# Thirteen hand-written orders of a fused four-layer attention kernel, laid anew

## Chip, cores and metric

One core of one Trainium2 chip runs the whole program. The metric is device time in microseconds (us) of one execution, as the median of the runs shown.

## What is computed

The input is 8 images of 16x16 tokens with 192 channels. Six parts follow one another, each with a residual: (1) windowed attention (14x14 windows, 12 heads of 16, relative positions) and an MLP of 768 with gelu; (2) attention over the 256 tokens of an image with relative positions, behind a group norm over the whole image; (3) causal attention over 512 tokens as written in the reference (two images a sequence), behind a layer norm; (4) a mixture of 8 experts, the best 2 of 8 a token, 512 hidden units with silu; (5) plain attention; (6) a last attention with an MLP, whose tokens are routed by rank to 4 nested channel widths. Cut to what matters:

```
x = L0_conv(x)                      # windows, relative positions, MLP
x = x + L1_conv(group_norm(x))      # relative positions
t = t + L2_attn(layer_norm(t))      # causal
t = t + L2_ffn(layer_norm(t))       # 8 experts, top 2
t = t + L3_attn(layer_norm(t))
t = t + L3_ffn(layer_norm(t))       # attention and MLP side by side
```

All products are f32 on TensorE.

## The kernel before, in words

**Two phases and a middle.** Four turns (`TURNS`), each with two images (`im` 0 and 1), do the layers L0, L1, L2 (first phase). A loop over 39 tiles of 128 tokens does the experts, with its order in `TILE_ORDER`. Four turns of a second phase do L3 and L4 (the last attention with its MLP, whose products are the `hidden` steps).

**One attention of one image** is a string of pieces. Every engine plays the same string, each its own part of each piece (`play`, line 205 on):

- `S` number k (`scores`): TensorE makes the scores of one unit (two heads) as rows of queries, and in the same piece those of an older unit the other way round. VectorE takes the maximum of the first (`row_max`, line 1672, or 1664, 1669 and 1670 for the padded and the causal layer); ScalarE takes exp of the second (line 1164). The next `S` writes its front scores to the same PSUM banks, so it waits for the maximum of this one.
- `T` number s (`shift`): TensorE transposes the maxima of a quad of four heads (line 659) when they are there, and VectorE adds them to the queries (line 1685). The turned scores of that quad need it.
- `V` number s (`values`): probabilities times values, once exp has run.
- `W` (`warm`): one product of the identity with itself, 256 columns, into a bank that nobody reads (`fill`, through the helper `mm` at line 542). It is called an unread product or a fill below. Each shows as two records in the trace.
- `c`, `n`, `h`: one step of a side job, which is a generator on each engine. `c` carries the image attended before through its tail and into the next layer (back-transposes at line 987, division at 1581, flips at 717, projection, norm, new q, k and v); `n` prepares the next image or turn (`first_a`, `first_b`; its transposes are at 794 and 933); `h` is the MLP of the last layer. A step that comes too late in a string is simply called later, and a step behind the generator's end does nothing.

The order is the program order of every engine at once: nothing overtakes, and a piece that waits holds all that stands behind it on its engine. The semaphores between the engines come from the pieces themselves, so the strings change no wait, only what stands where.

**Strings.** `START_A` is played once. A first-phase turn (`round_a`) plays `WITH_A1_L0`, `WITH_A1_L1`, `WITH_A2` twice (line 111 on; for L1 with image 1 and L2 with image 0), `WITH_A3_L2`, and in all turns but the last `WITH_A3_L0`. The second phase plays `PLAIN` once and then, a turn (`round_b`), `WITH_B1_NEXT`, `WITH_B1_HIDDEN`, `WITH_B2_HIDDEN` and, but for the last turn, `WITH_B2_NEXT`.

**The start of a second-phase turn** is the place with most VectorE work in a row: the last `c` of `WITH_B2_NEXT` brings the output of the turn before (lines 2131 and 2137), and the first `n` of `WITH_B1_NEXT`, which stands ahead of its `S0`, adds the experts' rows to the next turn's residual (line 2033) and takes its moments (1735, 1739, 1742). Only then comes the maximum of `S0`, for which `S1` waits.

Of the kernel before, what the change touches and what calls it, by code (L numbers as in the profile page):

```python
# [51 lines left out]
TILES = 2 * B * NTOK // 128 + E2 - 1  # L52
# [49 lines left out]
L1 = Attn("l1", HD ** -0.5, rel=HH, merge=True)  # L102
L2 = Attn("l2", HD ** -0.5, causal=True, merge=True)
# [7 lines left out]
PAIRS = 6  # L111


START_A = "SnSnSnTnSnSnSnTSnSVSnSTSnSVSnV"
WITH_A1_L0 = "SScWcScTcScWWScScTccScSVcScScWTWcWcSccSVScccVccc"
WITH_A1_L1 = "ScScTWSccSTWcWScVTcccScccScVcWcVWcccccccc"
WITH_A2 = "ScSTcWSccTSWcWSVcTSccScVcV"
WITH_A3_L2 = "ScScTWSccTSWcnVScWTcWnSWcnSVnnnnVnnWnn"
WITH_A3_L0 = "SccScSWTcSWWnWcSWncScTcnSnSnSnSVSTnnSnSVnnV"
PLAIN = "SnSnWTSnWSWTSWSVTSWSVSWV"  # L120
WITH_B1_NEXT = "nSncSncTSncnWnScWTScSVTcSncSVScnVcnWcc"
WITH_B1_HIDDEN = "nScnhSchTSchWhScWTScSVTcSncWSVScnVcnWcc"
WITH_B2_HIDDEN = "SchShTShcWhScTScSVTScSVScV"
WITH_B2_NEXT = "ScnSnTSncWnScTScSVTScSVScV"
FIRST_HOPS = 6
ROWS_A = 8
TILE_ORDER = "ccPcMcMcMcMcMcM" + "rM" * 7 + "M" * (TILES - 15) + "nnMM"


class Signals:  # L130
# [8 lines left out]
class Port:  # L139
# [16 lines left out]
    def next(self, name, n=1):  # L156

        self.seen[name] += n
        return self.s.sem[name], self.rounds * self.s.per[name] + self.seen[name]
# [60 lines left out]
def start_a(q, run, jobs):  # L220

    first, a1, a2, a3 = jobs
    for _ in first(q, 0):
        pass
    run(q, L0, 0, START_A, n=first(q, 1))


def round_a(q, run, jobs, more):

    first, a1, a2, a3 = jobs  # L230
    run(q, L0, 1, WITH_A1_L0, c=a1(q, 0))
    run(q, L1, 0, WITH_A1_L1, c=a1(q, 1))
    run(q, L1, 1, WITH_A2, c=a2(q, 0))
    run(q, L2, 0, WITH_A2, c=a2(q, 1))
    run(q, L2, 1, WITH_A3_L2, c=a3(q, 0), n=first(q, 0) if more else None)
    if more:
        run(q, L0, 0, WITH_A3_L0, c=a3(q, 1), n=first(q, 1))


def start_b(q, run, jobs, ahead=None):  # L240
# [5 lines left out]
    for _ in range(FIRST_HOPS):  # L246
        next(started[1], None)
    run(q, L3, 0, PLAIN, n=started[1])


def tiles(plan, begin, tile, **sides):

    k = 0
    for piece in plan:
        if piece == "P":
            begin()
        elif piece == "M":
            tile(k)
            k += 1
        elif sides[piece] is not None:  # L260
            next(sides[piece], None)
    assert k == TILES


def round_b(q, run, jobs, more):

    first, hidden, b1, b2 = jobs
    ahead = [first(q, im) if more else None for im in range(IMGS)]
    run(q, L3, 1, WITH_B1_NEXT, c=b1(q, 0), n=ahead[0])
    run(q, L4, 0, WITH_B1_HIDDEN, c=b1(q, 1), n=ahead[1], h=hidden(q, 0))  # L270
    run(q, L4, 1, WITH_B2_HIDDEN, c=b2(q, 0), h=hidden(q, 1))
    if more:
        run(q, L3, 0, WITH_B2_NEXT, c=b2(q, 1), n=ahead[1])
    else:
# [26 lines left out]
def program(nc, a, out, per):  # L301

    with ExitStack() as ctx:
# [236 lines left out]
        def _(pe):  # L540
# [369 lines left out]
            def chain_a3(q, im):  # L910

                yield from back(q, im, "after qkv" if im == 0 or q.turn < TURNS - 1 else None)
                yield from project(q, L2, im)
                yield from normed(q)
                flip(q, xl[:, q.turn * TT:(q.turn + 1) * TT, :], im)
                yield
                yield from gate_logits(q, rout[:, :, 0:E2], im)
                pe.wait_ge(*q.next("gate_in"))
                yield
# [145 lines left out]
            for t in range(TURNS - 1):  # L1065
                q.stage(t, t + 1)
                round_a(q, run, jobs, True)
            q.stage(TURNS - 1)
            round_a(q, run, jobs, False)

            def route():

                yield
                yield
                ranks(LATE, ALL, 2)
                yield
# [47 lines left out]

            tiles(TILE_ORDER, begin, tile, c=chain_a3(q, 1), r=route(), n=None)

# [14 lines left out]
        def _(act):  # L1141
# [153 lines left out]
            def chain_a3(q, im):  # L1295

                yield
                keep_xt(q, im)
                yield
                yield  # L1300
                yield
                yield
                keep_xt(q, im)
                yield
                yield from gate_exp(q, im)
                yield
# [68 lines left out]
            for t in range(TURNS - 1):  # L1375
                q.stage(t, t + 1)
                round_a(q, run, jobs, True)
# [3 lines left out]
            def keep(k):  # L1381
                if k == FIRST:
                    act.wait_ge(tabled, 2)
                place = act.value_load(table[0:1, 0, k:k + 1], min_val=0, max_val=(PLACES * E2 + E2 - 2) * 128)
                act.wait_ge(y_ready, k + 1)
                act.dma_start(placed_rows[bass.ds(place, 128), :], yst[:, k % 4, :]).then_inc(tile_out[k % 4], 16)
# [12 lines left out]

            tiles(TILE_ORDER, begin, tile, c=chain_a3(q, 1), r=None, n=None)  # L1400
            keep(TILES - 2)
# [139 lines left out]
        def _(dve):  # L1541
# [470 lines left out]
            def chain_a3(q, im):  # L2012
                divide(q)
                yield
                yield
                yield from later_norm(q, im, True)
                yield
                yield
                q.passed("turned", 2)
                r = probabilities(q, E2, im)  # L2020
                dve.tensor_tensor(pall[:, bass.ds(q.turn * TT + 2 * im, 2), :], ge[:, 2 * im:2 * im + 2, :], r,
                                  ALU.mult).then_inc(*q.adds("turn_end"))
                yield
                yield
# [151 lines left out]
            def route():  # L2176

                dve.wait_ge(sa.sem["turn_end"], TURNS * IMGS)
                choosing = choose(LATE, ALL, 2)
                next(choosing)  # L2180
                next(choosing)
                yield
                for _ in choosing:
                    pass
                yield
                read_ranks(LATE, ALL, 2)
                place(LATE, ALL)
                yield
                yield from second_table()
                yield  # L2190
                after(dve.tensor_scalar(imp[:, :], rrun[:, :], 1.0, 0.01, ALU.add, ALU.add))
                after(dve.reciprocal(rrun[:, :], imp[:, :]))
                after(dve.tensor_tensor(picked[:, :, :, :], picks[:, :, :, :],
                                        pall[:, :, :].unsqueeze(1).to_broadcast([128, 2, ALL, E2]), ALU.mult))
                weighed = picked.rearrange("p k i e -> p (k i) e")
                after(dve.tensor_tensor(weighed, weighed, rrun[:, :].unsqueeze(1).to_broadcast([128, 2 * ALL, E2]),
                                        ALU.mult))
                after(dve.tensor_reduce(share[:, 0:2, :].rearrange("p k i -> p (k i)"), weighed, AX.X, ALU.add))
                after(dve.tensor_tensor(share[:, 2, :], share[:, 0, :], share[:, 1, :], ALU.add))
                after(dve.reciprocal(share[:, 2, :], share[:, 2, :]))  # L2200
                after(dve.tensor_tensor(share[:, 0:2, :], share[:, 0:2, :],
                                        share[:, 2, :].unsqueeze(1).to_broadcast([128, 2, ALL]), ALU.mult))
# [20 lines left out]
            def norms():  # L2223

                for im in range(IMGS):
                    for _ in range(2):
                        next(begun[im])
                        yield
# [3 lines left out]
            normed_rows = norms()  # L2232
            tiles(TILE_ORDER, begin, tile, c=chain_a3(q, 1), r=route(), n=normed_rows)
            q = qb
# [182 lines left out]
```

## Time and profile before

| | |
|---|---|
| median of 3 runs | 1676.34 us (1671.5 to 1676.39) |
| the profiled execution | 1663.46 us |
| its span | 1661.7 us |
| TensorE busy | 1526.3 us, 92% |
| VectorE busy | 769.5 us, 46% |
| ScalarE busy | 531.2 us, 32% |
| mean granted TensorE clock | 0.98 |
| unread products in the trace | 392 records, two each |

Shares of the span are averages over stages with different limits. A stage is taken below from the first record of its `S0` to that of the next string. `S1e` means the end of piece `S1`. A clock of 1.00 is 2.4 GHz and one of 0.50 is 1.2 GHz.

### The profile page before, as it was taken

How to read it: one execution, taken by the hardware profiler on the slowest of the kernel's cores; microseconds unless marked ns; L12 is line 12 of the kernel's file. 1: busy time of each engine (PE TensorE's matmuls, PEld its weight loads, DVE VectorE, ACT ScalarE, POOL GpSimd, SP SyncE). 2: the span in 40 equal slices, each digit the busy share in tenths (PEclk: the TensorE clock that was granted, in tenths of full speed). 3: DMA queues.
4: the chain of work that ended last, by engine and by line, in shares of the span. 5: the costliest groups of instructions: out<-in, count | busy, mean ns of one | idle time of the engine just before them, and what ended most of it. 6: DMA issues, size and time to landing. Idle time of an engine off the chain costs nothing.

```text
span 1661.7 us, 36718 instructions
## 1 busy us (share of the span) xinstructions
PE 1526.3 (92%) x16006; PEld 1164.4 (70%) x16006; DVE 769.5 (46%) x1918; ACT 531.2 (32%) x820; POOL 152.9 (9%) x189
## 2 busy tenths in 40 slices
PE   6899999899999899999999999998899999999898
PEld 4577767677677677676777689975666666666566
DVE  4243445434445344364444533126644654554553
ACT  1223233233332232323333331123442343343342
POOL 1000000000000000010022101040110120000000
PEclk9899999999999999999999999999998999899999
DMA  9500000000000000000000447640000000000000
GB/s 305 226 1 2 2 1 2 2 2 1 1 2 2 2 2 2 1 2 2 2 21 25 139 127 219 181 129 1 1 20 10 2 20 11 1 1 1 11 1 10
DMA packets 28706, 61.92 MB, mean 37 GB/s; under 512 B 4473, under 2 KB 20828, under 8 KB 26915
## 3 DMA queue, kind: packets, MB, share of 16 engines
q1 hardware_dynamic: 19860, 49.45, 9.4%
q0 software_dynamic: 3072, 6.30, 1.3%
q10 hardware_dynamic: 5616, 3.84, 0.7%
q8 instruction: 127, 2.08, 0.5%
q14 instruction: 31, 0.25, 0.1%
HBM read 37.74 MB, written 21.82 MB: 36 GB/s over the span
## 4 chain that ended last, share of the span: by engine, by line
PE 76%; DVE 15%; ACT 4%; issue 2%; DMA 1%; SPq 1%; POOL 1%; ACTq 0%; DVEq 0%; POOLq 0%
PE ps L542 65%; DVE neg L1672 7%; ACT ring L1164 2%; PE ps L659 2%; PE ps L717 2%; PE ps L772 1%; PE ps L614 1%; DVE neg L1670 1%; PE ps L602 1%; PE ps L573 1%; PE ps L987 1%; DVE neg L1669 1%; DVE qm L1685 1%; DVE att L1581 1%; DVE moms L1735 1%
## 5 line engine op out<-in xcount | busy, mean ns | idle before, releaser
L1164 ACT ACTIVATE ring<-ps 128x1024 f32<-128x1024 f32 (+1 forms) x240 | 232.9, 981 | 361.0 <-PE ps L542 301.7
L1672 DVE TENSOR_REDUCE neg<-ps 128x4 f32<-128x1024 f32 x192 | 234.8, 1224 | 225.1 <-PE ps L542 225.1
L542 PE MATMUL ps<-kz,qt 32*128 32x256 f32 x1152 | 160.3, 402 | 28.2 <-DVE neg L1672 12.9
L542 PE MATMUL ps<-qm,kz 32*128 32x256 f32 x1152 | 159.9, 403 | 2.0 <-ACT ring L1164 1.1
L542 PEld LDWEIGHTS ps<-kz,qt 32*128 32x128 f32 x1152 | 90.0, 185 | 66.4 <-DVE neg L1672 31.2
L542 PE MATMUL ps<-ident 128*128 128x256 f32 x392 | 124.4, 415 | 9.9 <-DMA lw<-in_lw 9.3
L1443 POOL TENSOR_TENSOR rstds<-ves,nhalf 128x2 f32<-128x2 f32 x56 | 39.5, 706 | 998.2 <-DVE ves L1742 998.2
L542 PE MATMUL ps<-rw,relt 32*128 32x256 f32 (+1 forms) x864 | 118.0, 373 | 0.7 <-ACT xt L1207 0.7
L542 PE MATMUL ps<-ring,v 128*32 128x256 f32 (+1 forms) x1536 | 102.1, 376 | 7.0 <-ACT ring L1164 7.0
L542 PEld LDWEIGHTS ps<-qm,kz 32*128 32x128 f32 x1152 | 88.9, 185 | 22.0 <-issue 11.2
L542 PE MATMUL ps<-xt,lw 97*128 97x256 f32 x416 | 100.9, 394 | 2.8 <-DVE xp L1783 1.4
L542 PE MATMUL ps<-relt,rw 32*128 32x256 f32 x768 | 96.0, 374 | 0.0
L542 PEld LDWEIGHTS ps<-xt,lw 97*128 97x128 f32 x416 | 77.7, 194 | 21.3 <-issue 3.8
L1207 ACT ACTIVATE xt<-ps 97x512 f32<-97x512 f32 x72 | 42.9, 596 | 138.7 <-PE ps L717 138.6
L542 PEld LDWEIGHTS ps<-rw,relt 32*128 32x128 f32 (+1 forms) x864 | 81.0, 188 | 8.3 <-issue 4.0
L542 PEld LDWEIGHTS ps<-ident 128*128 128x128 f32 x392 | 66.9, 200 | 25.2 <-DMA lw<-in_lw 9.2
L542 PE MATMUL ps<-ring,rw 96*128 96x128 f32 x624 | 76.2, 275 | 0.4 <-DVE ring L2208 0.4
L542 PEld LDWEIGHTS ps<-ring,rw 96*128 96x128 f32 x624 | 72.8, 192 | 0.7 <-issue 0.6
L659 PE MATMUL ps<-ident,neg 128*128 128x128 f32 x240 | 50.9, 294 | 23.0 <-DVE neg L1672 14.2
L542 PE MATMUL ps<-lw 32*128 32x256 f32 x384 | 56.2, 411 | 12.9 <-DVE neg L1672 9.7
L542 PEld LDWEIGHTS ps<-ring,v 128*32 128x32 f32 x1536 | 39.4, 110 | 40.6 <-issue 13.1
L542 PEld LDWEIGHTS ps<-relt,rw 32*128 32x128 f32 x768 | 62.4, 186 | 2.7
(285 smaller groups left out, 2624.5 us busy)
## 6 DMA issues: line engine op xcount, KB each, us to landing
rw<-in_moe SPq DMA_DIRECT2D x39, 384.0 KB, 3.6
rows_by_expert<-late SPq DMA_DIRECT2D x8, 1536.0 KB, 21.3
rw<-rows_by_expert SPq DMA_DIRECT2D x39, 96.0 KB, 3.1
rows_by_expert<-zone ACTq DMA_DIRECT2D x39, 96.0 KB, 3.6
lw<-in_moe SPq DMA_DIRECT2D x1, 1920.0 KB, 8.1
out<-xall SPq DMA_DIRECT2D x4, 384.0 KB, 2.7
lw<-in_lw SPq DMA_DIRECT2D x2, 720.0 KB
fc<-in_fc SPq DMA_DIRECT2D x2, 576.0 KB
```

Of the source, the lines that this page charges most:

```text
L542: return pe.matmul(o, w, m, start=start, stop=stop)
L573: last = pe.matmul(ps[:, b + j, half * 128:half * 256 + 128], qb[r, im, l.rows_of[s], hs], kb[r, im, s, 0:128 + 128 * half], start=False, ...
L602: last = pe.matmul(ps[:, b + j, half * NTOK:NTOK + half * 128], kb[r, im, s, hs], qm[r, s, half * 128:NTOK], start=False, stop=True, skip_ ...
L614: pe.matmul(o, w[:, :], m[:, :].unsqueeze(1).to_broadcast([128, 2, 128]), start=True, stop=False, skip_group_check=True)
L659: last = pe.transpose(ps[:, 5, half * 128:half * 128 + 128], neg[:, l.noted[s], half, :], ident[:, :])
L717: last = pe.transpose(ps[0:CH + 1, 6 + c, i * 128:(i + 1) * 128], z[:, 2 * im + i, c * CH:c * CH + CH + 1], ident[:, :])
L772: last = pe.matmul(o[r, :, k, :], rwt[:, at % l.rel, r], qi[:, :, at, :], start=k == 0, stop=True, skip_group_check=True)
L987: last = pe.transpose(ps[:, 6 + i, s * 128:(s + 1) * 128], ou[:, s, i * 128:(i + 1) * 128], ident[:, :])
L1164: act.activation(dst, src, ACT.Exp).then_inc(*q.adds("exp_done"))
L1207: act.activation(xt[:, :, im * NTOK:(im + 1) * NTOK], ps[0:CH + 1, 6:8, 0:NTOK], ACT.Copy)\
L1443: pool.tensor_tensor(rstds2[:, part, i2], ves[:, part, i2], nhalf[:, 0:2], ALU.pow)\
L1672: ins = dve.tensor_reduce(at, ps[:, b:b + 2, :].rearrange("p j (f k) -> p j f k", f=2), AX.X, ALU.max, negate=True)
```

## The change

It lays the thirteen strings anew. `WITH_A2` becomes `WITH_A2_L1` and `WITH_A2_L2`, one for each of its two uses. No string has another number of `S`, `T`, `V`, `c`, `n`, `h`, `r` or `M`; only their order and the number of `W` differ. Counted from the strings, `W` goes from 0 to 3 in `START_A`, and in a whole first-phase turn from 28 (6, 5, 3, 3, 6, 5) to 18 (8, 2, 0, 1, 5, 2), from 23 to 16 in the last; in the second phase it stays at 6 in `PLAIN`, goes from 3 to 5 in `WITH_B1_NEXT`, stays at 4 in `WITH_B1_HIDDEN`, goes from 1 to 0 in `WITH_B2_HIDDEN` and stays at 1 in `WITH_B2_NEXT`.

```diff
-START_A = "SnSnSnTnSnSnSnTSnSVSnSTSnSVSnV"
-WITH_A1_L0 = "SScWcScTcScWWScScTccScSVcScScWTWcWcSccSVScccVccc"
-WITH_A1_L1 = "ScScTWSccSTWcWScVTcccScccScVcWcVWcccccccc"
-WITH_A2 = "ScSTcWSccTSWcWSVcTSccScVcV"
-WITH_A3_L2 = "ScScTWSccTSWcnVScWTcWnSWcnSVnnnnVnnWnn"
-WITH_A3_L0 = "SccScSWTcSWWnWcSWncScTcnSnSnSnSVSTnnSnSVnnV"
-PLAIN = "SnSnWTSnWSWTSWSVTSWSVSWV"
-WITH_B1_NEXT = "nSncSncTSncnWnScWTScSVTcSncSVScnVcnWcc"
-WITH_B1_HIDDEN = "nScnhSchTSchWhScWTScSVTcSncWSVScnVcnWcc"
-WITH_B2_HIDDEN = "SchShTShcWhScTScSVTScSVScV"
-WITH_B2_NEXT = "ScnSnTSncWnScTScSVTScSVScV"
+START_A = "SWWnSnSnTnWSnSnSnTSnSVSSnSTSnVnSV"
+WITH_A1_L0 = "SScWcScTWcSWcScScTccScScVScWcWWTWccWScSVScccVcccc"
+WITH_A1_L1 = "ScSWTcSccTScScVTccccSccScVccWVcccccccc"
+WITH_A2_L1 = "ScSTcSccTScSVcTSccSccVV"
+WITH_A2_L2 = "ScScTcScTSWcSVcTScSccVVc"
+WITH_A3_L2 = "ScSWTcSccTScnVScWTcnSWWcnSVnnWnnnVnnn"
+WITH_A3_L0 = "SccScSTcWSWncSncScTcnSnSnSnSVSnTnSnnSnVV"
+PLAIN = "nSWnnSTSSWWTSWSVTSWSVSWV"
+WITH_B1_NEXT = "nScnWSnTncScnWnScWTScSVTcSnSVScncVWncWcc"
+WITH_B1_HIDDEN = "nSchncShSTchWWhSTcScSVWTcSWcnSVScnVccnc"
+WITH_B2_HIDDEN = "SchShSThchScTScSVTScSVScV"
+WITH_B2_NEXT = "ScSnTSncnScSTcSnVTScSVcSWV"
...
-TILE_ORDER = "ccPcMcMcMcMcMcM" + "rM" * 7 + "M" * (TILES - 15) + "nnMM"
+TILE_ORDER = "ccPccMMcMcMcrMrMrMrMMMrMrMrMcMMMMMMMMMMMMMMMMMMMMMMMnMMnM"
...
-    run(q, L1, 1, WITH_A2, c=a2(q, 0))
-    run(q, L2, 0, WITH_A2, c=a2(q, 1))
+    run(q, L1, 1, WITH_A2_L1, c=a2(q, 0))
+    run(q, L2, 0, WITH_A2_L2, c=a2(q, 1))
```

## Rows read from the trace of the kernel before

**Rows 1.** The page: busy time of TensorE, and the chain by engine and line.

```profile
PE 1526.3 (92%) x16006; PEld 1164.4 (70%) x16006; DVE 769.5 (46%) x1918; ACT 531.2 (32%) x820; POOL 152.9 (9%) x189
...
PE ps L542 65%; DVE neg L1672 7%; ACT ring L1164 2%; PE ps L659 2%; PE ps L717 2%; PE ps L772 1%; PE ps L614 1%; DVE neg L1670 1%; PE ps L602 1%; PE ps L573 1%; PE ps L987 1%; DVE neg L1669 1%; DVE qm L1685 1%; DVE att L1581 1%; DVE moms L1
```

**Rows 2.** Windows: both `WITH_A2` stages; from:to, length, each engine's busy time, clock, DMA.

```profile
415.74:444.46 28.72, 27.45 (x300) 20.65 (x299) 11.97 (x20) 9.49 (x13) 0.70 (x1) 1.00 0.00 1
444.46:468.12 23.66, 22.36 (x231) 16.54 (x227) 10.57 (x26) 8.60 (x14) 0.70 (x1) 1.00 0.01 1
```

**Rows 3.** Timeline, first `WITH_A2`, S3 to S4: start, us, engine, line, [idle before].

```profile
428.43 1.13 PE L542 MATMUL ps<-ident 128*128 128x256 f32 x4
428.53 1.23 DVE L1672 TENSOR_REDUCE neg<-ps 128x4 f32<-128x1024 f32 x1 [0.15 <-PE ps L542]
...
429.81 0.48 PE L542 MATMUL ps<-kz,qt 32*128 32x256 f32 x2 [0.25 <-DVE neg L1672]
```

**Rows 4.** The chain of work: one fill on it (start, us, what), at 302.84.

```profile
302.84 0.43 PE ps L542 x2
```

**Rows 5.** Timeline, second `WITH_A2`, from the projection behind S2 to S4.

```profile
451.52 1.57 PE L542 MATMUL ps<-wp,xt 97*128 97x192 f32 x8
...
453.13 0.56 DVE L1707 TENSOR_TENSOR x<-ps,x 128x384 f32<-128x384 f32 x1 [0.47 <-PE ps L542]
...
454.73 0.42 DVE L1685 TENSOR_TENSOR qm<-ps,qt 128x256 f32<-128x256 f32 x1
...
455.40 0.68 DVE L1670 TENSOR_REDUCE neg<-ps 128x2 f32<-128x512 f32 x1
...
456.14 0.28 PE L614 MATMUL ps<-tri,ident 128*128 128x256 bf16 x1 [0.47 <-DVE neg L1670]
```

**Rows 6.** Timeline, `START_A`: the end of S8, the value product n9, and T2 behind S9.

```profile
61.78 0.29 PE L542 MATMUL ps<-relt,epad 32*98 32x60 f32 x1 [1.10 <-issue]
...
62.00 2.53 PE L542 MATMUL ps<-lw,xp 97*128 97x192 f32 x8
...
68.65 0.44 PE L659 MATMUL ps<-ident,neg 128*128 128x128 f32 x2 [1.52 <-DVE neg L1678]
```

**Rows 7.** Windows: five us of `START_A`, columns as in rows 2.

```profile
60.00:65.00 5.00, 3.90 (x22) 2.94 (x21) 1.23 (x1) 0.81 (x2) 0.00 (x0) 0.74 0.72 296
```

**Rows 8.** Timeline, `PLAIN`: a value product between S0 and S1.

```profile
1119.67 1.57 PE L542 MATMUL ps<-late,xp 97*128 97x192 f32 x8
```

**Rows 9.** Timeline, first `WITH_B1_NEXT`: T0 of the maxima, behind the flip.

```profile
1147.40 0.44 PE L659 MATMUL ps<-ident,neg 128*128 128x128 f32 x2 [0.34 <-DVE neg L1672]
```

**Rows 10.** Timeline, a `WITH_B1_HIDDEN`: S3 behind the gelu, the flip, and T1.

```profile
1465.45 0.48 PE L542 MATMUL ps<-kz,qt 32*128 32x256 f32 x2 [0.25 <-ACT zone L1337]
...
1466.52 0.68 PE L717 MATMUL ps<-ident,zone 128*97 128x128 f32 x4
...
1467.98 0.44 PE L659 MATMUL ps<-ident,neg 128*128 128x128 f32 x2 [0.35 <-DVE neg L1672]
```

**Rows 11.** Timeline, `WITH_B2_NEXT` into `WITH_B1_NEXT`, the second turn.

```profile
1268.86 1.02 ACT L1164 ACTIVATE ring<-ps 128x1024 f32<-128x1024 f32 x1 [1.23 <-PE ps L542]
...
1270.35 0.75 DVE L2131 TENSOR_TENSOR zone<-ps,gate 128x48 f32<-128x48 f32 x4 [6.95 <-PE ps L542]
...
1271.98 1.53 DVE L2033 SCALAR_TENSOR_TENSOR xall<-rw,share,xall 128x192 f32<-128x192 f32 x4 [0.18 <-DVE xall L2137]
...
1274.56 1.22 DVE L1672 TENSOR_REDUCE neg<-ps 128x4 f32<-128x1024 f32 x1
...
1275.84 0.92 PE L542 MATMUL ps<-lw 32*128 32x256 f32 x6 [2.60 <-DVE neg L1672]
```

**Rows 12.** Windows: five us of the second turn, and `WITH_B1_NEXT` in two turns.

```profile
1280.00:1285.00 5.00, 5.00 (x16) 3.63 (x13) 1.23 (x1) 0.20 (x1) 0.00 (x0) 0.50 0.00 0
...
1142.42:1180.39 37.97, 32.83 (x279) 23.94 (x275) 24.95 (x72) 14.19 (x24) 3.39 (x4) 1.00 0.00 1
...
1407.90:1453.19 45.29, 39.01 (x278) 28.24 (x275) 27.88 (x82) 14.30 (x24) 4.12 (x5) 0.85 0.03 9
```

More of the change, by code:

```diff
@@ L111 @@
 PAIRS = 6
-START_A = "SnSnSnTnSnSnSnTSnSVSnSTSnSVSnV"
-WITH_A1_L0 = "SScWcScTcScWWScScTccScSVcScScWTWcWcSccSVScccVccc"
-WITH_A1_L1 = "ScScTWSccSTWcWScVTcccScccScVcWcVWcccccccc"
-WITH_A2 = "ScSTcWSccTSWcWSVcTSccScVcV"
-WITH_A3_L2 = "ScScTWSccTSWcnVScWTcWnSWcnSVnnnnVnnWnn"
-WITH_A3_L0 = "SccScSWTcSWWnWcSWncScTcnSnSnSnSVSTnnSnSVnnV"
-PLAIN = "SnSnWTSnWSWTSWSVTSWSVSWV"
-WITH_B1_NEXT = "nSncSncTSncnWnScWTScSVTcSncSVScnVcnWcc"
-WITH_B1_HIDDEN = "nScnhSchTSchWhScWTScSVTcSncWSVScnVcnWcc"
-WITH_B2_HIDDEN = "SchShTShcWhScTScSVTScSVScV"
-WITH_B2_NEXT = "ScnSnTSncWnScTScSVTScSVScV"
+START_A = "SWWnSnSnTnWSnSnSnTSnSVSSnSTSnVnSV"
+WITH_A1_L0 = "SScWcScTWcSWcScScTccScScVScSWcWWTWccWScSVScccVcccc"
+WITH_A1_L1 = "ScSWTcSccTScScVTccccSccScVccWVcccccccc"
[8 more added lines that the diff above has]
+WITH_B2_NEXT = "ScSnTSncnScSTcSnVTScSVcSWV"
 FIRST_HOPS = 6
 ROWS_A = 8
-TILE_ORDER = "ccPcMcMcMcMcMcM" + "rM" * 7 + "M" * (TILES - 15) + "nnMM"
+TILE_ORDER = "ccPccMMcMcMcrMrMrMrMMMrMrMrMcMMMMMMMMMMMMMMMMMMMMMMMnMMnM"
 class Signals:
```

## The prediction

> **What bounds the kernel.** I read the page first, then TensorE's waits by phase, then windows of five us for the clock, then windows by stage, and last the timelines of TensorE, VectorE and ScalarE against the strings. The page says that TensorE is busy 92% of the span and that products of line 542 are 65% of the chain [rows 1]. So there are some 135 us without a product (1661.7 less 1526.3), and the strings can only win from these, from fills, and from stretches at half clock.
>
> The stages show how the waits arise. The two `WITH_A2` stages idle for 1.27 and 1.30 us (28.72 less 27.45, 23.66 less 22.36) with three fills in each [rows 2]. Such a gap is set by VectorE: between S3 and S4 its maximum takes 1.23 us; two fills lie in the gap, and then TensorE still waits 0.25 us [rows 3]. The gap is 1.4 us (428.43 to 429.81) whether fills lie in it or not. That is the rule I apply to all thirteen strings: a gap between two S is the longer of VectorE's maximum with its handshake, about 1.3 us, and the useful products put there. A fill in a shorter gap is free, and taking it away brings nothing.
>
> **The change, part by part.** *Fills.* Three come in at the start, ten go in each of three turns and seven in the last: 34 fewer in the first phase. In the second, four times two come and four go: 4 more. Net 30 go. One that lies on the chain costs 0.43 us [rows 4]; all 30 would be 12.9 us. From below it is nothing. I walked the gaps of a first-phase turn with both orders. Nearly every removed W had a wait behind it or has one in its place, as in [rows 3]: 0. That is the nearest row, and 12.9 stays as the far end. What covers them is VectorE's maximum; were it shorter, they would pay.
>
> *`WITH_A2_L2`.* The projection (c3, 1.57 us) moves from behind S2 to ahead of it [rows 5]. Before S2, TensorE must then await the flip of c2, ScalarE's copy and the projection; behind S2 it has nothing, as T1 needs S2's maximum. On VectorE the residual (453.13) to the moments stood behind the projection, in the shadow of S3; now they follow the maximum directly, so nothing is lost there, but the whole row of maximum, residual, moments, addition (0.42) and maximum starts when S2 ends. S2 would end near 452.5 instead of 451.6; S4 comes at about 456.6 instead of 456.14. I take +0.5, four times: +2. Ends 0 and +4.
>
> *The other first-phase strings.* In `WITH_A1_L1`, T1 moves ahead of S3, which takes the addition (0.42 [rows 5]) out of the gap S3 to S4 but puts the transposes in TensorE's way: about -0.1. `WITH_A3_L0` frees T0 from a fill ahead of it and three fills from a gap: -0.3, less 0.15 for an addition that now comes behind a position sum. `WITH_A3_L2` loses one fill: -0.1. `WITH_A1_L0` and `WITH_A2_L1` come out even. Half a us a turn at most: -2. Ends -4 and +1.
>
> *`START_A`.* n9 moves from behind S8 to behind S9. TensorE stood 1.10 us there and the value product then took 2.53 us [rows 6], against 1.57 for the same size later [rows 8]; the granted clock is 0.74 there over five us [rows 7], which is part 1.2 GHz. The new order stands still between S8 and S9 instead (1.3), but covers S9's maximum with n9, where it waited 1.52. One wait for two (-1.3), a product of normal speed (-1.0), and probably faster values behind it (-1): I take -3.5, ends -8 and 0: other parts of the start may keep their clock too, with two new fills behind S0, or none may.
>
> *`PLAIN`.* The product between S0 and S1 (1.57 [rows 8]) filled that gap; now it stands ahead of S0 and a fill is there. +1.4, as the gap stays 1.3. The tiles are bound by TensorE in both orders; the two norms come one or two tiles earlier: -0.5.
>
> *`WITH_B1_NEXT`.* The flip c2 (0.6) stood ahead of T0, which still waited 0.34 us [rows 9]. Behind T0 it no longer hides: +0.6, four times +2.4.
>
> *`WITH_B1_HIDDEN`.* T1 moves directly behind S3, ahead of the flip (0.68 with its tail). It waits for S3's maximum whatever stands ahead [rows 10], so the flip falls behind the wait: +0.6. A second fill ahead of S3 replaces a wait of 0.25 by 0.43: +0.2. Four times 0.8: +3.1. Queued behind T1 on TensorE is all of S4, and VectorE's gate work shifts with it. `WITH_B2_HIDDEN` loses a fill in a gap set by gelu: -0.1 each, -0.4.
>
> *`WITH_B2_NEXT`, c6 ahead of S8.* This is the one that counts. VectorE works in a row from the end of the products of c6: 2131 at 1270.35, 2137, 2033, the moments, and only at 1274.56 the maximum of the next S0; TensorE waits 2.60 us [rows 11]. Moved ahead of S8 (about 1.1 us of products), the row starts 1.1 us earlier. S8, exp (1.02) and V2 come later by about as much, so that S0 ends near 1273.5, just when VectorE is free. S1 comes about 1.0 earlier, and the idle time is two short pieces instead of one of 2.6. Twice -1.0; in the last turn there is no n, and the later V2 costs +1.1: together -0.9.
>
> *The clock there.* Behind the 2.60 us the granted clock is 0.50 (1280 to 1285) [rows 12]: 1.2 GHz after an idle TensorE. In the third turn `WITH_B1_NEXT` has a clock of 0.85 and takes 45.29 us, in the first 1.00 and 37.97 [rows 12]: 7.3 us more, of which the wait is 2.6 at most, so 4.7 are the clock's. With the gap broken up, and a fill ahead of S1, I take the clock as kept in both turns, at 4.5 each as a little of it may be lost elsewhere: -9. Ends -10 and 0.
>
> Sum: +2 - 2 - 3.5 + 1.4 - 0.5 + 2.4 + 3.1 - 0.4 - 0.9 - 9 = -7.4. The profiled execution took 1663.46 us, so it would be 1656.1. It is 12.9 us below the median of the runs, 1676.34; against that median the forecast is 1669.0. A measurement of this kernel can tell some 0.3% (5 us) from no change.
>
> **The rivals.** *First, the fills pay in full.* If TensorE's sequencer, not VectorE, sets the gaps, the 30 fills bring 12.9 more: 1656. For it speaks that most of the chain is TensorE's [rows 1]; against it the wait right behind two fills [rows 3]. 12%.
>
> *Second, the clock at the turn's start stays lost*, or a half-clock stretch comes elsewhere in its stead. Then the sum is +1.6: about 1678. For it: the new order keeps waits of 0.7 to 1.3 us right behind S1. 25%.
>
> *Third, slower: the first phase loses the clock.* In both `WITH_A2` stages it is 1.00 [rows 2], and fills lie in their gaps. Now `WITH_A1_L1`, `WITH_A2_L1` and `WITH_A2_L2` have three or four of them empty in a turn, and `WITH_B1_HIDDEN` has an empty one behind S3. A short stretch at 1.2 GHz costs about 1.6 us (in `START_A` 1.0 on one product alone [rows 6, 8], and I reckon 0.6 on the scores beside it). It decides from some ten of them on, two or three a turn; at that mark it eats the gain and brings 1685. Against it: these stages already idle 1.3 us each at full clock [rows 2], and the products around the gaps are dense. The Trainium skill, "TensorE: Matmul & The Clock Gate", section "What's actually happening", says that "the default state is throttled, and activity releases the throttle", and a fill is activity; by that rule alone the removed fills are the risk of this change. 23%.
>
> **How the numbers follow.** The forecast, 1669, gets 40%. The range takes in the first rival at 1656 and the third at 1685, with some room for terms at both ends: 1654 to 1687. Faster by over 0.3%: most of the forecast (0.34), the first rival (0.12) and a little of the second (0.04), 0.50. Slower: 0.19 of the third, 0.06 of the second and 0.02 of the forecast, 0.27. The rest, 0.23, is within.
>
> **What would show it.** Right: the wait of 2.60 at S1 of `WITH_B1_NEXT` at 1.5 or less in the second and third turn, clock 1.00 behind it, that stage near 39 us; T1 of `WITH_B1_HIDDEN` waiting 1.3 us; `WITH_A2_L1` still 28.7 us long with no fill in it; `WITH_A2_L2` about 24.2; a START of some 3 us less. Wrong: windows of the first phase below clock 1.00; stages of L1 and L2 shorter by 0.43 a fill; or half-clock stretches of the second phase as long as before.

## The result, and the profile after

| | |
|---|---|
| after, median of 6 runs | 1654.74 us (1651.0 to 1659.05) |
| before, median of 6 runs | 1673.92 us (1670.7 to 1681.83) |
| ratio | 0.9887, 95% interval 0.986 to 0.9915 |
| profiled execution after, its span | 1654.98 us, 1653.2 us |
| mean granted TensorE clock | 0.987 |

The medians lie 19.2 us apart, and by the ratio the change saves 18.9 us; the forecast was 7.4. The direction is right, the forecast size less than half of what came. One line of the change is shown further up with an `S` too few: the new `WITH_A1_L0` of the kernel is `SScWcScTWcSWcScScTccScScVScSWcWWTccWScSVScccVcccc`, with 13 `S` like the old one.

The page of the kernel after: busy time of TensorE, and the chain by engine and line. All lines of the program stand one higher than before.

```profile
PE 1500.8 (91%) x15946; PEld 1148.4 (69%) x15946; DVE 769.0 (47%) x1918; ACT 531.1 (32%) x820; POOL 152.1 (9%) x189
...
PE ps L543 66%; DVE neg L1673 7%; ACT ring L1165 2%; PE ps L660 2%; PE ps L718 2%; PE ps L773 1%; PE ps L574 1%; PE ps L615 1%; DVE neg L1671 1%; PE ps L603 1%; DVE moms L1736 1%; DVE neg L1670 1%; PE ps L988 1%; DVE qm L1686 1%; DVE negp L1665 1%
```

Against [rows 1] TensorE has 60 records less, which are the 30 net fills. It is busy 25.5 us less, of which the 30 fills at 0.43 us are 12.9; most of the rest is work that ran at a higher clock. The shares of the chain are those of before. That the fills' time is not what was gained, the stages show. These are the windows of both `WITH_A2` stages after:

```profile
411.93:440.65 28.72, 25.96 (x293) 19.73 (x293) 11.98 (x20) 9.49 (x13) 0.70 (x1) 1.00 0.00 1
440.65:464.62 23.97, 21.68 (x227) 15.91 (x223) 10.48 (x26) 8.61 (x14) 0.70 (x1) 1.00 0.01 1
```

The first has lost three fills and is as long as in [rows 2], 28.72 us: TensorE is busy 1.49 us less and idles that much more. The second is 0.31 us longer, where 0.5 was reckoned. The clock is 1.00 in both. The gap of [rows 3] looks like this on TensorE and VectorE after (timelines):

```profile
424.31 0.38 PE L543 MATMUL ps<-relt,rw 32*128 32x256 f32 x2
...
424.73 1.23 DVE L1673 TENSOR_REDUCE neg<-ps 128x4 f32<-128x1024 f32 x1 [0.16 <-PE ps L543]
...
426.01 0.48 PE L543 MATMUL ps<-kz,qt 32*128 32x256 f32 x2 [1.31 <-DVE neg L1673]
```

Both fills are gone, and the wait for the maximum is 1.31 us in place of two fills and 0.25.

Second turn of the second phase, the place of [rows 11]: timelines of VectorE and TensorE after.

```profile
1266.96 0.75 DVE L2132 TENSOR_TENSOR zone<-ps,gate 128x48 f32<-128x48 f32 x4 [5.70 <-PE ps L543]
...
1268.59 1.53 DVE L2034 SCALAR_TENSOR_TENSOR xall<-rw,share,xall 128x192 f32<-128x192 f32 x4 [0.18 <-DVE xall L2138]
...
1270.11 1.13 PE L543 MATMUL ps<-lw 32*128 32x256 f32 x8
...
1271.26 0.84 PE L988 MATMUL ps<-ident,ou 128*128 128x128 f32 x6
...
1271.29 1.23 DVE L1673 TENSOR_REDUCE neg<-ps 128x4 f32<-128x1024 f32 x1
...
1271.94 0.60 PE L543 MATMUL ps<-ident 128*128 128x256 f32 x2
1272.57 1.13 PE L543 MATMUL ps<-lw 32*128 32x256 f32 x8
```

`S0` (at 1270.11) ends at 1271.24, and VectorE starts its maximum 0.05 us later. The back-transposes and one fill lie in the gap, and `S1` starts at 1272.57 without a wait; before, it waited 2.60. The stages behind it, from back-transposes to back-transposes in the second turn (windows before, then after), and the same stage in the third turn, after:

```profile
1272.40:1317.70 45.30, 38.95 (x275) 28.24 (x275) 27.06 (x81) 14.47 (x23) 4.82 (x6) 0.85 0.03 10
```

```profile
1271.26:1309.64 38.38, 33.95 (x279) 24.41 (x279) 25.06 (x73) 14.36 (x23) 4.81 (x6) 1.00 0.00 1
...
1407.41:1446.42 39.01, 36.26 (x284) 26.11 (x283) 24.56 (x71) 15.44 (x24) 4.09 (x5) 0.96 0.01 1
```

In the second turn the clock is 1.00 instead of 0.85, and the stage 6.92 us shorter. In the third the clock is 0.96, and the stage took 39.01 us (45.25 before).

In `WITH_B1_HIDDEN` T1 now stands ahead of the flip; the timeline has the wait that was named, 1.39 us, and the flip behind it [rows 10]:

```profile
1455.11 0.44 PE L660 MATMUL ps<-ident,neg 128*128 128x128 f32 x2 [1.39 <-DVE neg L1673]
1455.39 0.60 PE L718 MATMUL ps<-ident,zone 128*97 128x128 f32 x4
```

The sums of the two profiled executions, stage by stage: START 85.21 to 81.28 us; the first phase 873.36 to 874.19; from its end on 703.13 to 697.73. That is -3.9, +0.8 and -5.4, together -8.5 us, near the forecast's -7.4. The rest of the difference of the medians is that the profiled execution of before was 10.5 us shorter than its median (1663.46 to 1673.92), and that of after is not (1654.98 to 1654.74). The first question of the experiments is what these 10.5 us are.

### The profile page after: what moved, and what is told of

Read it like the earlier page. It is cut to its first block, busy times and chain, and to the rows that moved or that the text cites. A ratio compares the mean times of both kernels' runs of the same rounds, so it can differ in the third digit from the quotient of the medians.

```text
span 1653.2 us, 36589 instructions
## 1 busy us (share of the span) xinstructions
PE 1500.8 (91%) x15946; PEld 1148.4 (69%) x15946; DVE 769.0 (47%) x1918; ACT 531.1 (32%) x820; POOL 152.1 (9%) x189
## 4 chain that ended last, share of the span: by engine, by line
PE 76%; DVE 16%; ACT 4%; issue 2%; DMA 1%; SPq 0%; POOL 0%; ACTq 0%; DVEq 0%; POOLq 0%
PE ps L543 66%; DVE neg L1673 7%; ACT ring L1165 2%; PE ps L660 2%; PE ps L718 2%; PE ps L773 1%; PE ps L574 1%; PE ps L615 1%; DVE neg L1671 1%; PE ps L603 1%; DVE moms L1736 1%; DVE neg L1670 1%; PE ps L988 1%; DVE qm L1686 1%; DVE negp L1665 1%
## 5 line engine op out<-in xcount | busy, mean ns | idle before, releaser
L543 PE MATMUL ps<-ident 128*128 128x256 f32 x332 | 108.4, 423 | 10.3 <-DMA lw<-in_lw 9.7
L543 PEld LDWEIGHTS ps<-ident 128*128 128x128 f32 x332 | 57.3, 201 | 31.7 <-issue 15.7
```

The costliest lines, as they stand in the source:

```text
L543: return pe.matmul(o, w, m, start=start, stop=stop)
```

## The experiments

A run's START is read up to the first back-transposes of `WITH_A1_L0`; half-clock time is counted from windows of 1 us.

### The kernel before once more

No edit.

> The kernel before, unchanged. The profiled pair lies 8.5 us apart and the medians 19 us. If the gap rule and the clock are the whole story, the profiled execution of before (1663.5 us, 66 us at half clock) was one with few half-clock stretches, and a typical one of about 1674 us has some 20 us more of them, with the same waits elsewhere. If the profiler itself shortened it, this profile has 66 us at half clock again and about 1663 us.

1672.38 us, ratio 1.0009 (0.9983 to 1.0034). Its profiled execution has a span of 1671.1 us, 9.4 more than the first one's, with the same program. START took 91.83 us (before: 85.21), the first phase 873.33 (873.36), the rest 705.94 (703.13). So the missing time is START's, 6.6 us, and 2.8 of the second phase. By the mean clocks, 0.970 and 0.980, some 100 us of this execution ran at half clock and 67 of the first one: about 34 more, where some 20 were expected. Timeline of TensorE, then windows of five us:

```profile
29.72 0.71 PE L542 MATMUL ps<-kz,qt 32*128 32x256 f32 x8 [2.23 <-DVE negp L1664]
```

```profile
30.00:35.00 5.00, 3.91 (x38) 3.04 (x35) 2.33 (x4) 0.00 (x0) 0.00 (x0) 0.57 1.11 394
35.00:40.00 5.00, 3.84 (x14) 2.72 (x13) 2.94 (x8) 1.49 (x4) 0.00 (x0) 0.50 1.01 430
40.00:45.00 5.00, 5.00 (x32) 3.70 (x32) 1.29 (x2) 0.97 (x2) 0.82 (x1) 0.50 1.01 424
...
55.00:60.00 5.00, 4.92 (x99) 3.60 (x100) 1.47 (x3) 1.59 (x2) 0.00 (x0) 0.70 1.00 424
```

Behind a wait of 2.23 us for the padded layer's maximum the clock is half until 58 us: 27.3 us. The first profile has the same wait, of 2.23 us at 29.36, but the clock fell only at 35, behind further waits of 1.16 and 0.37 us, and was back before 46: 10.2 us. In three of the other four traces with this string it is half for 3.4 us right behind the wait, back for as long, and half again from 36.5 to 57; in the fourth (`a2_no_fills`) it is half from 34.6 to 55. So the long stretch mostly starts 5 to 7 us behind the wait of 2.23. START in all six traces with the old string (four are of kernels below, whose start is unchanged): 85.21, 87.89, 91.00, 91.12, 91.18 and 91.83. The time at half clock in it: 17.1, 27.3, three times 34.1, and 37.5. The first profile has the least of both. The forecast had been built on it.

### Half of the change each

`first_only` has the seven strings of `START_A` and the first phase new and the rest old; `second_only` has the tiles and the five second-phase strings new and the rest old.

> Before, with the seven strings of the first phase new and the rest old: 34 fills fewer. Gap rule: START 3.9 us shorter, the turns together even, -4 us, ratio 0.9975, plus what the second phase's clock does by chance. If the fills pay: -18 us, 0.989. If the first phase loses the clock: slower.

> Before, with the tile order and the five strings of the second phase new and the first phase old: four fills more. Gap rule and clock: -5 us against an execution like the profiled one, and up to -15 if a typical execution of before has more half-clock stretches in the second phase: ratio 0.991 to 0.997. If the fills of the first phase pay: no change or slower.

`first_only`: 1661.62 us, ratio 0.9943 (0.9918 to 0.9968), against 0.9975 expected, which was reckoned from the short START of the first profile. START 81.34 us, the first phase +0.8, the second as in the trace before it (706.42). `second_only`: 1663.05 us, ratio 0.9943 (0.9923 to 0.9963). START 91.18, the part behind the first phase 697.74, to 0.01 us that of the kernel after; its ratio lies in the middle of the expected 0.991 to 0.997. The product of the two ratios is 0.9886, and the whole change measured 0.9887: the halves add, each worth 0.57%, some 9.5 us.

### c6 ahead of S8, alone

```diff
-WITH_B2_NEXT = "ScnSnTSncWnScTScSVTScSVScV"
+WITH_B2_NEXT = "ScnSnTSncWnScTScSVTScSVcSV"
```

> Before, with nothing but c6 moved ahead of S8 in WITH_B2_NEXT. Gap rule and clock: that stage +1.0 us in three turns, WITH_B1_NEXT 1.0 shorter in the second and third turn by the wait and another 4.5 each if the clock stays at 1.00: about -9 us, ratio 0.994. If the fills or the first phase carry the gain: within 2 us of before.

1662.67 us, ratio 0.994 (0.9916 to 0.9965), as expected. TensorE at the second turn's `S1`, and that turn's `WITH_B1_NEXT`:

```profile
1282.67 1.13 PE L542 MATMUL ps<-lw 32*128 32x256 f32 x8 [0.46 <-DVE neg L1672]
```

```profile
1281.36:1319.23 37.87, 32.75 (x274) 23.90 (x274) 25.05 (x73) 14.35 (x23) 4.82 (x6) 1.00 0.00 1
```

The wait is 0.46 us in place of 2.60, the clock 1.00 in place of 0.85, the stage 7.43 us shorter; `WITH_B2_NEXT` is 1.00 longer in each of its three uses. With 0.994 for this one letter's place and 0.9943 for the tiles and all five strings, the others bring nothing on balance that these runs can tell.

### The gap filled, not shortened

How much of the 7.43 is the wait's, and how much the clock's? Six fills in the gap ahead of `S1` leave the gap and take away the idleness.

```diff
-WITH_B1_NEXT = "nSncSncTSncnWnScWTScSVTcSncSVScnVcnWcc"
+WITH_B1_NEXT = "nSncWWWWWWSncTSncnWnScWTScSVTcSncSVScnVcnWcc"
```

> Before, with six fills (2.6 us) put ahead of S1 in WITH_B1_NEXT, into the wait for the maximum; c6 stays where it was. If the clock is lost to that idle time: clock 1.00 behind it in the second and third turn, WITH_B1_NEXT near 40 us instead of 45 to 46 with the wait not shorter, ratio 0.994; the fills cost 2.1 us in the first and last turn, where the wait was short. If the clock does not hang on that gap: 45 us, ratio 1.003.

1668.07 us, ratio 0.996 (0.9939 to 0.9982). Timeline and window at the second turn:

```profile
1286.94 2.75 PE L542 MATMUL ps<-ident 128*128 128x256 f32 x12
1289.70 1.13 PE L542 MATMUL ps<-lw 32*128 32x256 f32 x8
```

```profile
1286.26:1326.27 40.01, 35.34 (x286) 26.06 (x286) 27.08 (x81) 14.36 (x23) 4.82 (x6) 1.00 0.04 11
```

The fills take the whole gap, and `S1` comes no earlier, but the clock stays 1.00: 45.30 less 40.01 is 5.29 us, the clock's price with no wait shortened. And 40.01 less 37.87 is 2.14, just what the wait shrank by (2.60 less 0.46). The two make up the 7.43. In the first and the last turn, where the old string had no such wait, the fills cost 5.15 and 6.69 us where 2.1 was expected, with half-clock stretches there; so this is no repair, and the ratio is 0.996 against 0.994 expected. Over the four turns that sums to +1.3 us, yet the median is lower than before: the profiled execution, 1674.26 us, was the second longest of its twelve, so these losses are probably not in every execution. The gain of 5.29 I rest on the two turns, which agree (40.01 and 40.03).

### The start: its fills and its order apart

```diff
-START_A = "SnSnSnTnSnSnSnTSnSVSnSTSnSVSnV"
+START_A = "SWWnSnSnTnWSnSnSnTSnSVSnSTSnSVSnV"
...
+START_A = "SnSnSnTnSnSnSnTSnSVSSnSTSnVnSV"
```

The first is `start_fills`, the second `start_order`; each is alone with all other strings old.

> Before, with only the three fills of the new START_A put into the old order (two behind S0, one behind n4). If the clock at the start is what those fills buy: no half-clock stretch of 20 us and more behind S0, the first back-transposes at 83 to 86 us instead of 91, ratio 0.996. If the new order of S9, n9 and T2 does it: 91 us, ratio 1.000.

> Before, with the new START_A less its three fills. If the fills behind S0 keep the clock: still a long half-clock stretch from 30 us, the first back-transposes near 90 us, ratio 0.999. If the order does it: 82 us, 0.994.

`start_fills`: 1665.73 us, ratio 0.9965 (0.9941 to 0.9988), START 82.77. Behind `S0` the wait of 2.23 us is now 1.17, with two fills in it. Windows:

```profile
40.00:45.00 5.00, 5.00 (x36) 3.82 (x36) 1.29 (x2) 0.97 (x2) 0.82 (x1) 0.68 1.01 426
45.00:50.00 5.00, 5.00 (x58) 3.75 (x60) 2.39 (x4) 1.06 (x2) 1.09 (x3) 1.00 1.01 430
```

The first half-clock stretch is 6.8 us, from 36.3 to 43.2. `start_order`: 1666.26 us, ratio 0.9957 (0.9931 to 0.9982), START 85.80, with a first half-clock stretch of 20.5 us:

```profile
45.00:50.00 5.00, 5.00 (x36) 3.42 (x35) 1.42 (x4) 0.20 (x1) 1.09 (x3) 0.50 1.01 430
```

Much the same work stands in both at 45 us; one does it at 2.4 GHz, the other at 1.2. So the fills cut the long stretch: it ends between 41.0 and 43.2 us in all six traces with the three fills, and between 45.4 and 58.0 in all seven without.

They do not keep the clock from falling, though. It falls between 34 and 38 us in each of the six. Which fill does the work is not shown, as no run parts them. The two behind `S0` fill half of the 2.23 us wait; with them no stretch begins at 30 us, where four of the seven traces without them have one. The third stands in dense work that is already at half clock. Its line, and windows of that work with the fill (`start_fills`) and without any (`start_order`):

```profile
40.98 1.06 PE L542 MATMUL ps<-ident 128*128 128x256 f32 x2
```

```profile
38.70:43.20 4.50, 4.50 (x32) 3.32 (x31) 0.73 (x1) 0.60 (x1) 0.55 (x1) 0.50 1.01 424
```

```profile
38.50:56.00 17.50, 17.50 (x102) 12.71 (x104) 3.68 (x6) 2.02 (x4) 1.91 (x4) 0.50 1.01 427
```

TensorE is busy without a break in both; with the fill, the clock came back 2.2 us after it. The order seems to act on the later stretches: in `start_order` none comes behind 57 us, where the old string has two (10.2 us in all, from 74 us on) in four of its six traces. But the five traces with the whole new string have one or two of 3.4 us there, so this rests on one trace. By the ratios the fills alone are worth 0.35%, the order alone 0.43%, both with the other first-phase strings (`first_only`) 0.57%; the intervals leave open whether they overlap. The order alone was expected at 1 us or so; that missed. The Trainium skill, "TensorE: Matmul & The Clock Gate", section "What's actually happening", has TensorE throttled by default, with activity releasing the throttle. The trace of `fill_gap` agrees with it: with the same gap full of unread work, the clock was 1.00 and not 0.85. At the start the agreement is looser, as TensorE was busy for 17.50 of 17.50 us at a clock of 0.50.

### Fills of both A2 stages taken out

```diff
-WITH_A2 = "ScSTcWSccTSWcWSVcTSccScVcV"
+WITH_A2 = "ScSTcSccTScSVcTSccScVcV"
```

> Before, with the three fills of WITH_A2 taken out in both uses and nothing else changed: 24 fills fewer. Gap rule: the two stages stay at 28.2 and 23.7 us from back-transposes to back-transposes, ratio 1.000. If fills pay their 0.43 us: 10 us less, 0.994. If empty gaps lose the clock in the first phase: clock below 1.00 there, slower.

1672.07 us, ratio 1.0012 (0.9989 to 1.0035): nothing, with 24 fills less. Windows of both stages:

```profile
418.46:447.19 28.73, 25.97 (x294) 19.73 (x293) 11.98 (x20) 9.49 (x13) 0.70 (x1) 1.00 0.00 1
447.19:470.85 23.66, 20.86 (x224) 15.61 (x221) 10.57 (x26) 8.60 (x14) 0.70 (x1) 1.00 0.01 1
```

The lengths are those of [rows 2] to 0.01 us and the clock is 1.00. Fills paid in full would have given 10.3 us (24 x 0.43), and a lost clock a longer stage. Both fall.

### A version that keeps only what gained

`hybrid` takes back the steps that the trace shows at a loss. Against the kernel after:

```diff
-WITH_A2_L2 = "ScScTcScTSWcSVcTScSccVVc"
-WITH_A3_L0 = "SccScSTcWSWncSncScTcnSnSnSnSVSnTnSnnSnVV"
-PLAIN = "nSWnnSTSSWWTSWSVTSWSVSWV"
-WITH_B1_NEXT = "nScnWSnTncScnWnScWTScSVTcSnSVScncVWncWcc"
-WITH_B1_HIDDEN = "nSchncShSTchWWhSTcScSVWTcSWcnSVScnVccnc"
+WITH_A2_L2 = "ScSTcSccTScSVcTSccSccVV"
+WITH_A3_L0 = "SccScSTcWSWncSncScTcnSnSnSnSVSTnnSnnSnVV"
+PLAIN = "SnSnWTSnWSWTSWSVTSWSVSWV"
+WITH_B1_NEXT = "nScnWSncTSncnWnScWTScSVTcSnSVScncVWncWcc"
+WITH_B1_HIDDEN = "nSchncShSTchWhScWTScSVWTcSWcnSVScnVccnc"
```

`gains_only` has the strings of START and the first phase new (with the same `WITH_A2_L2` as `hybrid`), `WITH_B2_HIDDEN` new, c6 ahead of S8, and all else old. `after_again` is the kernel after.

> The strings of the kernel after, with the steps taken back that its profile shows at a loss: WITH_A2_L2 is the string of WITH_A2_L1 (-1.2 us over four turns), T2 of WITH_A3_L0 ahead of the last n (0), PLAIN as before (-1.4), the flip ahead of T0 in WITH_B1_NEXT (0.5 x4: -2.1) and, with one fill less, ahead of T1 in WITH_B1_HIDDEN (0.5 x4: -2.1). Theory (a term is what stands behind a wait or ahead of it, the terms add): some 5 to 7 us less than the kernel after on the same chip, ratio to before 0.985. Rival (the half-clock stretches move with every string and are as large as these terms): B1_NEXT or B1_HIDDEN gain their 0.5 each at full clock, but some stretch of the second phase comes or goes, and the sum stands anywhere between 0.982 and 0.992.

> First-phase strings of the kernel after (WITH_A2_L2 as WITH_A2_L1), WITH_B2_HIDDEN of after and WITH_B2_NEXT with c6 ahead of S8 and nothing else moved; PLAIN, the tiles, WITH_B1_NEXT and WITH_B1_HIDDEN as before. Theory: first-phase strings 0.9943 and c6 0.994 were measured alone, so about 0.988, and 0.9875 with the shorter WITH_A2_L2, as good as the kernel after with five of the thirteen strings as before. Rival (what was measured alone doesn't add up): 0.990 or more.

> The kernel after, unchanged, on the same chip as the two others: 0.9887 if the first comparison holds; a second profile says how much of the 41.7 us at half clock comes back in the same places (theory: the start stays near 81.3 us and the turns' starts at full clock; rival: these were the luck of one execution, as the start of the kernel before was).

| on one chip | median | ratio to before, interval |
|---|---|---|
| before | 1670.89 us | |
| `after_again` | 1652.54 | 0.989 (0.9847 to 0.9932) |
| `gains_only` | 1651.97 | 0.9869 (0.9828 to 0.9911) |
| `hybrid` | 1648.08 | 0.9856 (0.9816 to 0.9896) |

`hybrid` is 4.5 us below the kernel after; 5 to 7 were expected. Where both run at full clock its terms came as reckoned: `WITH_A2_L2` is 23.66 us again, `WITH_B1_NEXT` 37.89 and `WITH_B1_HIDDEN` 37.87, each 0.5 less than after. This window is the first of them:

```profile
439.19:462.85 23.66, 20.87 (x225) 15.62 (x221) 10.57 (x26) 8.60 (x14) 0.70 (x1) 1.00 0.01 1
```

`WITH_A3_L0` is 0.3 shorter in two of its three uses and 0.4 longer in the third, where nothing was expected. But `hybrid` also has a long half-clock stretch, from `PLAIN` into its first `WITH_B1_NEXT`, from 1133 to 1150 us, with TensorE busy all through. Here are TensorE's last wait ahead of it (timeline), and windows:

```profile
1132.85 1.76 PE L543 MATMUL ps<-qm,lw 32*128 32x256 f32 x8 [0.59 <-ACT ring L1165]
```

```profile
1135.00:1140.00 5.00, 5.00 (x30) 2.26 (x26) 0.32 (x3) 1.70 (x2) 0.72 (x1) 0.50 0.00 0
1140.00:1145.00 5.00, 5.00 (x31) 3.09 (x24) 1.23 (x1) 0.87 (x2) 0.00 (x0) 0.50 0.00 0
```

No wait of TensorE is longer than 0.70 us in the 20 us ahead of this stretch. `PLAIN` is the old string here, and in the kernel before, with the same waits at that place (0.70, 0.70, 0.69, 0.69, 0.32 and 0.59 us), the clock stayed 1.00. So a clock lost here needs no gap of 1.3 us or more.

This profiled execution, 1655.69 us, is also the longest of the seven. The intervals of the ratios overlap, so that `hybrid` beats the kernel after is likely but not settled; its six other runs all lie below the six of `after_again`. `gains_only` is level with the kernel after, with `PLAIN`, `WITH_B1_NEXT`, `WITH_B1_HIDDEN` and the tiles as before and `WITH_B2_NEXT` changed by c6 alone; as it also has the shorter `WITH_A2_L2` (-1.2 us), those edits earned nothing that can be told. START was 84.11 us in `after_again`, 82.63 in `gains_only` and 80.43 in `hybrid`. The mean clock of `after_again` is 0.987, that of the first profile after, and its starts of the second and third turn are at full clock, as expected.

## Why the prediction was right in direction and too small

**What bounds the kernel, and the gap rule: right.** A gap between two `S` is VectorE's maximum or the useful products, whichever is longer. `WITH_A2_L1` lost its fills and nothing of its length, and `a2_no_fills` shows the same alone.

**Fills at 0: right** in the first phase. The first rival's 1656 us lies within 1.3 us of the result, but its mechanism fell: no stage became shorter by its fills.

**First-phase strings: right as a whole.** `WITH_A2_L2` +0.31 a turn (0.5 forecast); the first phase as a whole +0.8 against 0. One part missed: `WITH_A3_L0` was to become 0.15 shorter a turn and became 0.11, 0.11 and 0.52 longer. The third rival, the clock lost there, fell: no stretch of the first phase has a clock below 1.00 in any trace.

**`START_A` at -3.5: the step that failed in size.** One wait for two came as forecast: after, TensorE waits 1.32 us between S8 and S9, and T2 has no wait (`S10` stands ahead of it now too, behind n9). The product of normal speed came only in part. n9's product takes 1.57 us and not 2.53, but the 3.4 us at half clock are still there and now lie on S9's scores, so the forecast -1.0 is not a gain. Timeline and window of TensorE after, to be read against [rows 6]:

```profile
61.53 0.75 PE L543 MATMUL ps<-kz,qt 32*128 32x256 f32 x2 [1.32 <-DVE neg L1673]
...
65.15 1.57 PE L543 MATMUL ps<-lw,xp 97*128 97x192 f32 x8
...
68.58 0.44 PE L660 MATMUL ps<-ident,neg 128*128 128x128 f32 x2
```

```profile
61.60:65.00 3.40, 3.40 (x32) 2.64 (x32) 0.00 (x0) 0.00 (x0) 0.00 (x0) 0.50 0.51 211
```

Against the profiled execution the string gave -3.9: TensorE idles 2.0 us less in START (22.33 to 20.33), and is busy 1.9 less, as some 7 us less run at half clock and three fills are new. That this is near -3.5 is in part luck. For that execution had 10.2 us of half clock in the first stretch of START where the five others have 20.5 to 27.3, and START took some 91 us in four of six traces with the old string, against 80.4 to 84.1 in the five with the new one. The medians of those two sets, 91.1 and 81.3, are 9.7 apart. The prediction named the two new fills behind `S0` only for its far end of -8; with the third fill, which it did not name, they cut the long stretch. It then carried the 12.9 us between the profiled execution and the median over as if the change could not touch them; a good part of them was half-clock time that the change removes (START alone is 5.9 us longer in a usual execution).

**c6 ahead of S8: right in both its terms, as `c6_alone` and `fill_gap` show.** The wait less `WITH_B2_NEXT`'s own lengthening is -2.14 + 1.00 = -1.1 a turn (forecast -1.0), and the clock is -5.3 (forecast -4.5, far end -5). The second rival, that the clock stays lost at the turn's start, fell for these two turns. In the last turn its other half was right: `WITH_B1_NEXT` took 39.54 us and not 36.34, with half clock from 1556 to 1567. The other traces with the old second phase have 38.8 there but for one, so most of these 3.2 us are the short profile of before again; and `after_again` has the stretch one stage later, 35.07 us here and 40.48 in `WITH_B1_HIDDEN`.

**`WITH_B1_NEXT`'s flip +0.6, `WITH_B1_HIDDEN` +0.8:** 0.51 and 0.53 in turns at full clock. For the second, flip and fill together cost what the flip alone costs in the first. **`PLAIN` and the tiles at +0.9:** +0.10 in the pair of profiles, between 185.0 and 190.4 us over all traces, by the half-clock stretches at 1100 to 1130; the pair can't say what the order alone does. `WITH_B2_HIDDEN` -0.16 a use, as forecast (-0.1).

**What stays open.** Why the same program with the same wait has 10 us at half clock in one execution and 27 in another; which of the three new fills cuts the long stretch at the start, and by what the new order alone gains there; and which edit puts the stretches near 1105, 1120 and 1560 us where they are. They moved in every version.

## What to carry to other kernels

Before summing against one profiled execution, see how it stands to the median: where it is shorter by more than the measurement tells, the difference is itself a term, probably half-clock time, and a change of the order or the fills around such stretches can win from it. Reorder so that the wait in front of the longest row of VectorE work becomes short. Unread products are worth a trial where half-clock time stands, and not in every gap of 1.3 us: here one moved step brought half of the gain, three fills and a new order at the start the other half, and 24 fills elsewhere nothing. Take back, step by step, each edit that the trace at full clock shows at a loss.

## What the runs showed of the hardware

The length of a half-clock stretch isn't fixed by the program: 10.2, 20.5, 23.9 and 27.3 us were counted in the first stretch or two behind the same 2.23 us wait. Once the clock is at 1.2 GHz, a busy TensorE alone does not bring it back at once: it was busy 5.00 of 5 us at a clock of 0.50 in windows 40 to 45 of `before_again` and 1135 to 1145 of `hybrid`, and 17.50 of 17.50 in `start_order`. The clock can also fall without a long gap: at 1133 us of `hybrid` the longest wait in the 20 us before was 0.70 us. And empty gaps of 1.31 us in dense work cost no clock in any first phase of these traces.
